# Other places for the steps of the first stage in a table-ordered two-layer transformer kernel

### Which function is being tuned?

```python
def xcond(q_in, ctx, tau, delta, Wq, bq, Wk, bk, Wv, bv, Wo, bo):   # 16 heads of 32, 77 keys
    q, k, v = split(q_in @ Wq.T + bq), split(ctx @ Wk.T + bk), split(ctx @ Wv.T + bv)
    s = (einsum('bhqd,bhkd->bhqk', q, k) * tau + delta) / sqrt(32)
    return merge(softmax(s) @ v) @ Wo.T + bo

def ffn0(x):                       # 512 -> 64, 16 hidden values for each, -> 512
    s = x @ Win + bin_
    g = einsum('btmh,mh->btm', relu(s[..., None] * W1 + b1), W2) + b2
    return g @ Wout + bout

x = x + xcond(layernorm(x), ctx, ...)    # stage a, tiles 0 to 63
x = x + ffn0(layernorm(x))               # stage a, beside tiles 0 to 63
x = x + xcond(layernorm(x), ctx, ...)    # stage a, tiles 64 to 127
x = x + ffn1(layernorm(x))               # stages b and c: windowed attention, routing of
                                         # 256 + 512 tokens, attention over the routed tokens
```

### Which lines change?

New places for the steps of stage a. No instruction is added or taken away, and stages b and c are as before.

```diff
-TILE = {"scores": (14, 72), "sadd": (7, 60), "smax": (79,), "sub": (128,), "softexp": (140,), "den": (144,),
-        "norm": (165,), "ptrans": (270, 302), "pcopy": (259, 302), "pv": (342,), "ohi": (336,), "olo": (330,),
-        "wo": (388,), "xadd": (410,), "store": (598,)}
-LATE = {"xstat": (426,), "rsx": (451,), "zrow": (561,), "rmul": (648,), "route": (674,), "comb": (632,)}
-PREP = {"stats": (-409,), "aggr": (-408,), "rstd": (-346,), "ln": (-324, -322, -287, -241),
-        "bias": (-89, -49, -46, -26), "turn": (-271, -234, -217, -172), "xhi": (-291, -250, -222, -181),
-        "low": (-279, -235, -218, -193), "q": (-117, -72, -28, -23), "qcopy": (-140, -59, -58, -9)}
-FEED = {"stats": (720,), "aggr": (729,), "rstd": (738,), "ln": (749, 781, 800, 815), "bias": (848, 928, 956, 1009),
-        "turn": (784, 824, 885, 895), "xhi": (787, 810, 861, 901), "low": (788, 830, 866, 882), "win": (965,),
-        "sT": (947,), "relu": (958, 1032, 1044, 1046), "accu": (973, 1012, 1032, 1037),
-        "wout": (1097, 1098, 1106, 1108), "fadd": (1050, 1057, 1067, 1070), "storeb": (897,)}
-
-FIRST = {"keys0": (-1176, -1088, -980, -871), "vals0": (-812, -495, -338, -332), "dscale": (-1249,),
-        "whi0": (-1440, -1389, -1203, -1182, -1177, -1166, -1157, -1057, -1035, -1031, -854, -798),
-        "wlo0": (-1369, -1123, -1079, -1061, -951, -927, -872, -859, -759, -722, -523, -501), "loadk": (-701,),
-        "loadv": (-268,), "fprep": (-660,), "b2": (-193,), "cfadd": (-204,), "keys1": (-269, -157, 10, 28),
-        "vals1": (95, 100, 139, 180)}
+TILE = {"scores": (13, 74), "sadd": (16, 57), "smax": (80,), "sub": (116,), "softexp": (121,), "den": (144,),
+        "norm": (207,), "ptrans": (274, 310), "pcopy": (258, 307), "pv": (341,), "ohi": (321,), "olo": (339,),
+        "wo": (402,), "xadd": (419,), "store": (601,)}
+LATE = {"xstat": (433,), "rsx": (496,), "zrow": (568,), "rmul": (664,), "route": (671,), "comb": (632,)}
+PREP = {"stats": (-406,), "aggr": (-397,), "rstd": (-361,), "ln": (-327, -310, -289, -220),
+        "bias": (-156, -110, -39, 63), "turn": (-283, -231, -202, -182), "xhi": (-292, -255, -211, -185),
+        "low": (-270, -247, -187, -182), "q": (-100, -63, -8, -7), "qcopy": (-137, -74, -64, -14)}
+FEED = {"stats": (730,), "aggr": (738,), "rstd": (749,), "ln": (744, 755, 800, 844), "bias": (749, 922, 968, 1008),
+        "turn": (799, 832, 888, 902), "xhi": (771, 813, 849, 900), "low": (786, 843, 870, 882), "win": (959,),
+        "sT": (922,), "relu": (953, 976, 1030, 1032), "accu": (968, 993, 1040, 1043),
+        "wout": (1103, 1107, 1111, 1112), "fadd": (1044, 1049, 1057, 1058), "storeb": (976,)}
+
+FIRST = {"keys0": (-1306, -1097, -986, -916), "vals0": (-697, -407, -397, -387), "dscale": (-842,),
+        "whi0": (-1080, -985, -891, -859, -854, -817, -719, -697, -616, -566, -543, -477),
+        "wlo0": (-1537, -1326, -1300, -1138, -1027, -954, -947, -905, -903, -887, -841, -530), "loadk": (-960,),
+        "loadv": (-311,), "fprep": (-540,), "b2": (-239,), "cfadd": (-250,), "keys1": (-387, -148, -130, 0),
+        "vals1": (35, 82, 139, 189)}
```

### What did one profiled run look like?

One profiled execution on the slowest core, in us unless ns is written; L12 is line 12 of the kernel. 1 busy time (PEld: TensorE's weight loads), 2 busy tenths in 40 slices (PEclk: granted clock), 3 DMA queues, 4 the chain that ended last, 5 costly groups with the idle time before them and its releaser, 6 DMA issues.

```text
span 3094.6 us, 58489 instructions
## 1 busy us (share of the span) xinstructions
PE 2958.4 (96%) x24002; PEld 2307.7 (75%) x24002; DVE 2366.8 (76%) x3974; ACT 1540.0 (50%) x2349; POOL 1763.9 (57%) x1284
## 2 busy tenths in 40 slices
PE   7999999999999999999969999999999999988998
PEld 4777777777677777777747777777777777767886
DVE  4798898988899999899646766678878785566553
ACT  2577676676666665556424334443333333335443
POOL 1566566665669888988724544444545445575210
PEclk9999999999999999999989999999999999999999
DMA  4111101111122111110121111111222221132100
GB/s 164 35 35 51 58 29 56 41 52 58 45 70 70 41 52 52 55 56 25 66 78 42 55 55 59 55 61 49 68 88 89 76 79 55 53 128 65 35 18 11
DMA packets 87466, 180.42 MB, mean 58 GB/s; under 512 B 9526, under 2 KB 10294, under 8 KB 85664
## 3 DMA queue, kind: packets, MB, share of 16 engines
q1 hardware_dynamic: 82512, 161.73, 15.1%
q0 software_dynamic: 3968, 10.50, 1.2%
q10 hardware_dynamic: 720, 4.46, 0.3%
HBM read 106.05 MB, written 70.60 MB: 57 GB/s over the span
## 4 chain that ended last, share of the span: by engine, by line
PE 77%; DVE 12%; POOL 4%; issue 3%; ACT 2%; DMA 1%; POOLq 0%; SPq 0%; DVEq 0%; ACTq 0%
PE ps L264 16%; PE ps L266 15%; PE ps L265 15%; PE ps L271 8%; PE ps L259 4%; PE ps L1129 4%; PE ps L491 4%; PE ps L479 3%; PE ps L1149 3%; PE ps L500 3%; PE ps L1723 2%; DVE scol L678 1%; DVE Sb L636 1%; DVE mx L643 1%; DVE dn L648 1%
## 5 line engine op out<-in xcount | busy, mean ns | idle before, releaser
L827 POOL TENSOR_TENSOR Sb<-Sb,dn 128x1232 f32<-128x1232 f32 x128 | 289.0, 2258 | 203.0 <-DVE dn L651 202.9
L1536 POOL TENSOR_TENSOR Sw<-Sw,dw 128x1024 f32<-128x1024 f32 x128 | 242.3, 1894 | 234.6 <-DVE dw L1254 234.4
L1481 ACT COPY PU<-ps 128x512 f32<-128x512 f32 x256 | 141.5, 589 | 443.2 <-PE ps L271 442.2
L822 POOL TENSOR_TENSOR Sb<-Sb,mx 128x1232 f32<-128x1232 f32 x128 | 288.9, 2257 | 103.6 <-DVE mx L643 103.6
L777 ACT COPY PT<-ps 77x1024 f32<-77x1024 f32 x256 | 257.0, 1004 | 175.1 <-PE ps L491 173.2
L1531 POOL TENSOR_TENSOR Sw<-Sw,mw 128x1024 f32<-128x1024 f32 x128 | 243.4, 1901 | 122.3 <-DVE mw L1247 122.2
L264 PE MATMUL ps<-Wo,OTp 128*128 128x512 f32 x512 | 210.5, 411 | 28.7 <-DVE OTp L655 28.7
L1241 DVE TENSOR_TENSOR Sw<-ps,msk 128x1024 f32<-128x1024 f32 x128 | 155.6, 1216 | 107.3 <-PE ps L1129 107.2
L636 DVE TENSOR_TENSOR Sb<-ps,dlt 128x616 f32<-128x616 f32 x256 | 197.5, 771 | 43.0 <-PE ps L479 42.9
L264 PE MATMUL ps<-xT,Wq 128*128 128x512 f32 x512 | 213.8, 418 | 5.9 <-ACT QT L726 5.9
L264 PE MATMUL ps<-xU,Wl 128*128 128x512 f32 x512 | 211.4, 413 | 7.0 <-DVE xU L1214 7.0
(11 more groups left out here) (276 smaller groups left out, 8025.5 us busy)
## 6 DMA issues: line engine op xcount, KB each, us to landing
XB<-in_x SPq DMA_DIRECT2D x16, 1024.0 KB, 5.7
x_scratch<-XB SPq DMA_DIRECT2D x16, 1024.0 KB, 4.3
XB<-x_scratch SPq DMA_DIRECT2D x16, 1024.0 KB, 5.7
x_scratch<-XB SPq DMA_DIRECT2D x64, 256.0 KB, 2.0
XL<-x_scratch SPq DMA_DIRECT2D x64, 256.0 KB, 3.0
XY<-x_scratch SPq DMA_DIRECT2D x64, 256.0 KB, 2.8
y_scratch<-XY SPq DMA_DIRECT2D x64, 256.0 KB, 2.0
out<-yo SPq DMA_DIRECT2D x64, 256.0 KB, 2.0
```

Of the source, the lines that this page charges most:

```text
L822: G.tensor_tensor(sv, sv, last(mx[:, n % 2, :], NK), ALU.subtract).then_inc(g_sub, 1)
L827: G.tensor_tensor(sv, sv, last(dn[:, n % 2, :], NK), ALU.mult).then_inc(g_norm, 1)
L1536: G.tensor_tensor(weights(n, p), weights(n, p), last(dw[:, n % 2, 4 * p:4 * p + 4], 256), ALU.mult).then_inc(bg_norm, 1)
```

### How fast was the old version?

| | |
|---|---|
| median of 3 runs | 3096.42 us (3096.34 to 3104.32) |
| profiled execution: its time, its span | 3096.42 us, 3094.6 us |
| PE busy | 2958.4 us (96%) |
| PE weight loads busy | 2307.7 us (75%) |
| DVE busy | 2366.8 us (76%) |
| ACT busy | 1540.0 us (50%) |
| POOL busy | 1763.9 us (57%) |
| mean granted clock of TensorE | 0.983 |

### What was expected?

PE was taken to bound stage a; 0 us in the first pass and 21 us at most less some 4 us in the second made 17 us, to 3079 us, range 3068 to 3097.

### Faster or slower?

Slower: a run takes 1.5% more time than it did.

| | before | after |
|---|---|---|
| median | 3097.18 us (4 runs) | 3143.77 us (4 runs, 3143.63 to 3144.43) |
| ratio to the kernel before | 1 | 1.0147 (95% interval 1.0131 to 1.0164) |
| profiled span | 3094.6 us | 3159.4 us |
| PE busy | 96% | 94% |
| mean granted clock of TensorE | 0.983 | 0.975 |

The kernel became 46.6 us slower. The profiled execution of the changed kernel took 3161.28 us, 17.5 us above its median, and 13 us of its longer span lie behind stage a; so the stages are compared by blocks of stage a, not by the whole span.

A forecast was written before the change was run, and what follows sets the result against it.

The forecast's parts named there:

- The sum's one term for the whole first pass: First pass of stage a: PE is full, so nothing can be won there; 0 us expected.
- The strongest way to the other side: Stage a: moved bias, accu, relu steps make PE wait about 0.8 us in 32 blocks: 3120 us; chance of slower 0.08.
- the 21 us of the forecast: Second pass: rstd ahead of rmul shortens L599, gaining 1.6 us for each of about 13 blocks, 21 us at most.
- 17 forecast for all of it: Second pass: 21 us at most, less some 4 us because two bias steps delay rmul and norm: 17 us.
- The start: Start of stage a, where PE's order changes: at most 2 us either way.

### Why was the prediction wrong?

The forecast was 3079 us, faster; the kernel took 3143.77 us, slower by a ratio of 1.0147 (1.0131 to 1.0164).

**The main cause.** In the first pass, the change moves one pair of accu instructions on DVE, which add up the feed-forward, from behind sadd and xadd (which take the scores and the output of attention out of PSUM) to right behind smax (the maximum of the scores). The end of smax releases the 2.25 us sub on POOL, so the pair now runs beside it in every block. An accu reads both inputs from SBUF; it takes 0.75 us by itself, and the second of the pair 2.55 us there, the pair 3.39 us instead of 1.60. Behind it stands the sadd that frees the only PSUM place for the next scores, so PE, which had not waited once in this stretch, waits 1.70 us in each block of four tiles. With the relu and accu pairs put back and every other step left moved, the net loss was gone: 0.9996 (0.9986 to 1.0005) of the time before, with 2.7 of the 4.1 us a block back. With the relu and accu pairs moved alone in the kernel before, it was 1.0205 (1.0188 to 1.0222).

**The step that failed: "With PE full in the first pass nothing can be won there, so I expect 0 us there".** It is true that nothing could be won. It says nothing of what can be lost. PE was busy 578.62 of 578.70 us in twelve blocks, and each of its buffers was free just in time; DVE, at 519 us of the 579, had little to give. The sum's one term for the whole first pass was zero, and it came out at 49 us for twelve of its sixteen blocks. The strongest way to the other side did name the moved accu and relu steps, with 3120 us, but at a small chance and with 0.8 us a block, and gave no mechanism for them beyond how busy DVE is.

**The same mechanism was read in one place and not looked for in the others.** The forecast rested on L599, a tiny DVE instruction of the layer norm that took 2.40 us because rmul, a 2.36 us product on POOL, ran beside it. That was right. The next question, which other DVE instruction is held so and what POOL runs beside its new place, was not asked. The shortest and longest times of accu (L616) in the trace before, 0.73 and 1.60 us, would have answered the first half, and its new place behind smax on DVE, with sub released by smax, the second. The Trainium skill, page "SBUF — State Buffer", section "Who interferes with whom", says that a DVE instruction with two SBUF inputs contends with a GpSimd instruction that reads SBUF, that one with at most one SBUF input (outside the two-port modes) doesn't, and that the later of the two waits for the other to end. The trace agrees: accu goes from 0.75 to 2.55 us beside sub, sub from 2.25 to 2.69 us where an accu was ahead of it, while low (L604), with one input in PSUM, never took over 0.693 us.

**The stretch and the place.** With the pairs put back and four plain DVE instructions of 1.7 us in all, reading PSUM, set where the accu pair had stood, PE waited 0.83 us a block for sadd instead of 1.70, and blocks took 50.02 us against 49.64 without them. The pair there had cost 2.7 us a block, or 1.3 if only blocks without a fall of the clock are counted. So the place alone makes PE wait, but for half as long, and the rest goes with the stretch. The 0.38 us is a net price, as in that run the pair itself, now later, was stretched less (2.08 us instead of 3.41). The accu pair was never run in its new place with nothing on POOL beside it, so how the 1.70 us divide is known no closer than this.

**The rest of the first pass.** Of the 4.1 us a block, 1.4 stayed with the pair put back. There two bias steps on POOL, moved between sub and norm, ran beside the accu pair and stretched it to 3.41 us, and PE waited 0.77 us behind it. Putting those steps back too gave the pair its 1.59 us and took that wait away, but only 0.5 us a block; and with the accu pair alone put back PE did not wait there at all, with blocks of the same length (49.63 us). By the timeline the mixture of places made norm and sub late; one more accu, ahead of smax, still took 1.60 us beside a bias step of the feed-forward; and the moved ln, xhi and low steps weren't put back at all. So the stretch by bias is shown, and where the last 0.9 us a block come from stays open.

**The clock.** In the changed kernel the granted clock was 0.97 over the twelve blocks, so TensorE ran for part of them at the lower of its two levels (1.2 GHz). Blocks without a fall took 50.9 us, the others 52.4 or 53.7, which makes some 17 of the 49 us. Before, and with the pair put back, it stayed at the upper level. With the pairs moved alone PE waited more (30.2 us in twelve blocks against 25.2) and the clock did not fall there. What makes it fall is left open; that it wasn't foreseen is part of the miss.

**Second pass: mechanism right, term mis-sized.** The forecast took 1.6 us a block from rstd (the layer norm's last step on POOL) standing ahead of rmul. L599 did fall from 2.40 to 0.16 us. But DVE then reached sadd 1.40 us before PE had the scores, so PE's wait for olo, the DVE step that fills OTp, fell only from 1.69 to 0.94 us; blocks went from 42.54 to 41.85 us, 0.69 us. The forecast took the DVE time set free as time gained by olo, and did not ask what DVE would wait for next. The changed kernel also has a new wait of 0.56 us for ln, one step of which moved behind the routing's zrow on ACT. The step moved alone in the kernel before gave 0.9933 (0.9917 to 0.9950) of its time, 20 us, with blocks of 41.65 us: 0.9 us a block less, and none of the falls of the clock that had made three of eleven blocks 43.4 us long. That this comes near the 21 us of the forecast is partly luck: the gain per block was little more than half of the term, and the falls of the clock weren't in it. In the whole change the twelve blocks of the second pass gained 10.4 us, against 17 forecast for all of it.

**The start.** Forecast within 2 us; the first of the twelve blocks of the first pass began 4.8 us later. This was not taken apart.

### What carries over to other kernels?

When a step is moved in an engine's queue, write down what the other engines run at its new place, and what its new neighbour in front of it releases: an instruction set right behind the one that starts a long GpSimd operation runs beside it every time. An engine that is full can't be made faster by a new order but can well be made to wait, so a full engine's forecast needs a term for each buffer that is freed just in time. Once one stretched instruction is found in a trace, list the longest against the median time of every DVE group before counting on it.

### What did the runs show of the hardware?

- DVE instructions beside POOL: with two SBUF inputs of 128x512 the time went from 0.75 to 2.55 us; a tensor_scalar of 128x4 from 0.16 to 2.40 us beside a 2.36 us POOL product; one of 128x1 (L672) took 0.15 us each of 64 times in the kernel before, 14 of them wholly inside an rmul; with one operand in PSUM there was no stretch (0.693 us at most, 192 times).
- Four DVE subtractions of 128x256 with one operand in PSUM took 0.41 to 0.43 us each, beside the same sub in 15 of 16 blocks.
- POOL pays as well: sub took 2.69 instead of 2.25 us where an accu had started ahead of it, and two bias steps 2.96 to 3.00 instead of 2.54 us, where an accu ran beside them.
- The granted clock stayed at its upper level through twelve blocks with 2.5 us of PE waits in each (the pairs moved alone), and fell in eight short stretches through twelve blocks with 2.1 us in each (the changed kernel).
